# A third buffer for q and k rows, and one issuing engine, in a fused attention and MoE layer

**Trace summary.** The page is one execution under the profiler, slowest core; times in us unless marked ns, Lnnn a source line. Parts: engine busy times, 40 slices in busy tenths (PEclk is TensorE's granted clock), DMA queues, the critical chain, the costliest instruction groups (busy, mean ns, idle before and its releaser), DMA issues.

```text
span 455.5 us, 6183 instructions
## 1 busy us (share of the span) xinstructions
PE 353.4 (78%) x2172; PEld 178.8 (39%) x2172; DVE 233.8 (51%) x609; ACT 194.5 (43%) x277; POOL 114.8 (25%) x158
## 2 busy tenths in 40 slices
PE   1996962598975989599976988499928995698984
PEld 1532730244433534254434444344515442333442
DVE  5436579157742664256533664275515751477413
ACT  1874733343433344425350455044522535266830
POOL 5211563400057341400050005010310008720000
PEclk9997955578989799969995999799986999599996
DMA  6233230640035351752275425543385006620011
GB/s 194 95 44 60 26 61 1 81 58 8 0 97 76 43 47 51 110 101 81 72 143 71 141 72 108 89 110 106 88 95 104 21 13 110 171 56 3 0 47 46
DMA packets 28131, 33.02 MB, mean 72 GB/s; under 512 B 8033, under 2 KB 21537, under 8 KB 28097
## 3 DMA queue, kind: packets, MB, share of 16 engines
q1 hardware_dynamic: 21601, 25.16, 25.5%
q0 software_dynamic: 5072, 7.38, 11.5%
q10 hardware_dynamic: 1424, 0.04, 0.2%
HBM read 15.60 MB, written 4.28 MB: 44 GB/s over the span
## 4 chain that ended last, share of the span: by engine, by line
PE 55%; SPq 15%; DVE 14%; ACT 6%; DMA 5%; issue 4%; DVEq 0%; ACTq 0%
SPq L293 13%; PE ps L821 11%; PE ps L749 6%; DVE mx L1096 5%; PE ps L792 5%; PE ps L722 5%; PE ps L758 5%; ACT arena_p L640 5%; PE ps L804 4%; DMA stage<-split 3%; PE ps L680 3%; PE ps L777 2%; PE ps L699 2%; DVE w_sb L917 1%; PE ps L762 1%
## 5 line engine op out<-in xcount | busy, mean ns | idle before, releaser
L640 ACT ACTIVATE arena_p<-ps 128x1024 f32<-128x1024 f32 (+1 forms) x192 | 147.4, 811 | 125.7 <-PE ps L804 97.4
L1096 DVE TENSOR_REDUCE mx<-ps 128x1 f32<-128x512 f32 (+3 forms) x160 | 89.4, 592 | 35.0 <-PE ps L724 29.2
L821 PE MATMUL ps<-arena_p,v_full 128*32 128x512 f32 (+3 forms) x768 | 74.7, 508 | 0.6 <-ACT arena_p L640 0.6
L722 PE MATMUL ps<-stage 96*128 96x512 bf16 (+3 forms) x160 | 57.8, 399 | 13.4 <-DVE mx L1096 11.2
L792 PE MATMUL ps<-stage 98*128 98x512 bf16 (+1 forms) x192 | 54.9, 354 | 15.5 <-ACT arena_p L640 10.9
L804 PE MATMUL ps<-stage 98*128 98x512 bf16 (+1 forms) x192 | 48.8, 340 | 4.5 <-ACT arena_p L640 4.1
L301 POOL DMA_DIRECT2D stage<-split x48 | 27.0, 620 | 76.9 <-PE ps L804 65.3
L387 POOL DMA_INDIRECT wt<-xn_scratch,ids_sb x16 | 15.7, 984 | 116.7 <-PE ps L739 111.5
L645 ACT ACTIVATE small<-ps 128x176 f32<-128x176 f32 x24 | 7.6, 318 | 79.1 <-PE ps L749 79.1
L714 PE MATMUL ps<-stage 96*128 96x128 bf16 (+1 forms) x32 | 8.4, 337 | 42.0 <-DMA stage<-split 42.0
L722 PEld LDWEIGHTS ps<-stage 96*128 96x128 bf16 x160 | 16.9, 109 | 46.0 <-issue 23.3
(11 more groups left out here) (190 smaller groups left out, 466.2 us busy)
## 6 DMA issues: line engine op xcount, KB each, us to landing
w_sb<-in_w_dram SPq DMA_DIRECT2D x16, 352.0 KB
stage<-split SPq DMA_DIRECT2D x40, 96.0 KB
arena_o<-in_w_dram SPq DMA_DIRECT2D x16, 176.0 KB
stage<-split SPq DMA_DIRECT2D x40, 64.0 KB
ye_scratch<-wt SPq DMA_DIRECT2D x16, 128.0 KB, 1.8
stage<-split SPq DMA_DIRECT2D x56, 32.0 KB
acc<-in_x_dram SPq DMA_DIRECT2D x2, 512.0 KB, 4.5
wt<-in_wqkvo_dram SPq DMA_DIRECT2D x4, 256.0 KB, 6.4
```

What stands on the lines that cost most here:

```text
L640: A(to, ps[:, 1 + 2 * s:3 + 2 * s, off:CH], ACT.Exp, scale=SCALE).then_inc(done, 1)
L722: ins = M(b[:, 0:n1 - n0], lhs, ks[0:KR, pr, h, n0:n1], start=True, stop=not diag)
L821: ins = M(ps[c:c + 2 * HD, 0, off:CH], v_full[:, jb + s, g * GH + h, :], of, start=jb + s == 0, stop=end)
L1096: V.reduce_max(mx[:, it // TC, h, it % TC, pc:pc + 1], b[:, 0:n1 - n0], AX.X).then_inc(aux_free, 1)
```

**Timings so far.**

| | before |
|---|---|
| median of 3 runs | 453.52 us (452.94 to 457.52) |
| the profiled execution, its own time | 457.28 us |
| its span, first to last instruction | 455.5 us |
| TensorE matmul busy | 353.4 us (78%) |
| VectorE busy | 233.8 us (51%) |
| ScalarE busy | 194.5 us (43%) |
| GpSimd busy | 114.8 us (25%) |
| mean granted TensorE clock | 0.875 |

**Task.**

```python
x = hidden_states                         # (1, 1024, 256)
xn = layernorm(x)
q, k, v = heads(xn @ Wq.T), heads(xn @ Wk.T), heads(xn @ Wv.T)     # 16 heads of 16
scores = einsum('bhid,bhjd->bhij', q, k) / sqrt(16)
std_out = out_proj(softmax(where(causal, scores, neg)))
def splat_feats(x):                       # 8 splats a head
    diff = x[:, :, :, None, :] - positions[None, :, None]
    gauss = exp(-0.5 * sum(diff * diff, -1) / scales ** 2)
    dirp = tanh(einsum('bhsnd,hnd->bhsn', diff, dirn))
    return gauss, dirp
splat = (amp * qg) @ kg + strength * (amp * qg * qd) @ (kg * kd)
gsa_out = out_proj(softmax(where(causal, scores + sensitivity * splat, neg)))
attn = (1 - blend) * std_out + blend * gsa_out
# MoE: gate, top 2 of 16 experts, capacity 128 rows each, plus a shared expert
y = combine(silu(buf @ W1.T) * (buf @ W3.T) @ W2.T) + shared(xn)
return x + attn + y
```

**Patch.** It gives `qs` and `ks` a third buffer (`QB`), and SyncE issues one transfer of q or k rows in each of slots 0 to 11 and one of feature rows in each of slots 2 to 20. The maxima of the next group are placed in slots 0 to 20 where they stood in 5 to 19, and their shifts at 8 and 22 instead of 9 and 21. GpSimd issues no feature rows any more. In the prologue TensorE computes all features without the maxima of the first head pairs between them, the branch comes before those maxima instead of after all of them and holds a loop instead of eight copies of its body, and the order of the splitting and the engines that do its steps change: VectorE takes the third parts 0 to 3 and all remainders, GpSimd the third parts 4 to 7.

```diff
+    QB = 3
-        stage = [sb(f"stage{n}", [KS, 2, GH, T], bf16) for n in range(4)]
+        stage = [sb(f"stage{n}", [KS, QB if n < 2 else 2, GH, T], bf16) for n in range(4)]
-        SPLIT_ORDER = [(0, 0), (1, 0), (2, 0), (2, 1), (3, 0), (3, 1), (0, 1), (1, 1)]
-        LATE = (6, 7)
-        POOL_THIRDS = (1, 2, 3, 5)
+        SPLIT_ORDER = [(0, 0), (1, 0), (0, 1), (1, 1), (2, 0), (2, 1), (3, 0), (3, 1)]
+        POOL_THIRDS = (4, 5, 6, 7)
+        def rest_buf(at):
+            return rest_[:, at % 2, :] if at < 4 else arena_p[:, at - 2, :]
-        maxima = spread(max0, 5, 7) + [(9, ("shift", 0))] + spread(max1, 9, 19) + [(21, ("shift", 1))]
-        RELOAD = 21
+        maxima = spread(max0, 0, 5) + [(8, ("shift", 0))] + spread(max1, 6, 20) + [(22, ("shift", 1))]
+        N_QK, N_F = 12, 19
+        def load_qk_row(eng, g, b, j, done):
+            n, h = j // 6, j % 6 // 3
+            ...
+            eng.dma_start(stage[n][row:row + num * HD, b, h, :], src).then_inc(done, 16)
         # GpSimd, the loop over groups
-            for g in range(1, NG):
-                if g < NG - 1:
-                    pool.wait_ge(gsa_ready, g * NU)
-                    load_features(pool, g + 1, 1 - g % 2, 2, F_POOL, fp_in[1 - g % 2])
-                    load_features(pool, g + 1, 1 - g % 2, 3, F_POOL, fp_in[1 - g % 2])
         # SyncE, the loop over groups
             for g in range(NG):
-                if g < NG - 1:
-                    if g:
-                        sp.wait_ge(gsa_ready, g * NU)
-                    load_features(sp, g + 1, 1 - g % 2, 2, F_SP, f_in[1 - g % 2])
-                    load_features(sp, g + 1, 1 - g % 2, 3, F_SP, f_in[1 - g % 2])
-                    load_gaps(g + 1, 1 - g % 2)
                 for at, tasks in enumerate(PLAN[g]):
                     ...
-                    if at == RELOAD and g + 2 < NG:
-                        sp.wait_ge(std_ready, (g + 1) * NU)
-                        ...
-                        load_qk(g + 2, g % 2)
+                    if g and at == 0:
+                        sp.wait_ge(gsa_ready, g * NU)
+                    if g + 2 < NG and at < N_QK:
+                        load_qk_row(sp, g + 2, (g + 2) % QB, at, qk_in[(g + 2) % QB])
+                    if g + 1 < NG and 2 <= at < 2 + N_F:
+                        load_feature_row(sp, g + 1, (g + 1) % 2, at - 2, f_in[(g + 1) % 2])
         # TensorE, prologue
-            for n in range(n_feat):
+            for n in range(n_v):
                 prologue(n)
-            pe.wait_ge(qk_in[0], 192)
-            pe.wait_ge(consts, 1)
-            for t in max0:
-                aux(-1, t, 0)
-            for n in range(n_feat, n_v):
-                prologue(n)
-            aux(-1, ("shift", 0), 0)
-            for n in range(n_v, len(PRO)):
-                prologue(n)
-            for t in PRE1:
-                aux(-1, t, 0)
             pe.wait_ge(wide_ready, 1)
             ...
             with pe.If(needed > 0):
-                for g in range(NG):
+                with pe.Fori(0, NG) as g:
                     ...
+            pe.wait_ge(qk_in[0], 16 * N_QK)
+            for t in max0:
+                aux(-1, t, 0)
+            prologue(n_v)
+            aux(-1, ("shift", 0), 0)
+            for n in range(n_v + 1, len(PRO)):
+                prologue(n)
+            for t in PRE1:
+                aux(-1, t, 0)
         # VectorE, prologue
+            third_of(1)
-            product(0)
             rest_of(2)
             rest_of(3)
-            for t in max0:
-                aux(-1, t)
-            product(1)
+            third_of(2)
+            third_of(3)
+            product(0)
             rest_of(4)
             rest_of(5)
-            aux(-1, ("shift", 0))
-            third_of(4)
-            ...
+            product(1)
+            rest_of(6)
+            rest_of(7)
             # the branch, then:
+            for t in PRE0:
+                aux(-1, t)
+            for t in max1[0:8]:
+                aux(-1, t)
+            gate()
+            ...
```

More of the change, by code:

```diff
@@ L148, in bass_splat_attention_moe_layer @@
         ohs_ready, slots_ready, v_done = sem("ohs_ready"), sem("slots_ready"), sem("v_done")
-        first_part, squares, features, late_rest = sem("first_part"), sem("squares"), sem("features"), sem("late_rest")
+        first_part, squares, features = sem("first_part"), sem("squares"), sem("features")
         part_done = [sem(f"part_done{n}") for n in range(8)]
@@ L152, in bass_splat_attention_moe_layer @@
         xn_out, ids0_out, ids_out, ids_in = sem("xn_out"), sem("ids0_out"), sem("ids_out"), sem("ids_in")
-        qk_in = [sem(f"qk_in{n}") for n in range(2)]
+        qk_in = [sem(f"qk_in{n}") for n in range(QB)]
         f_in = [sem(f"f_in{n}") for n in range(2)]
-        fp_in = [sem(f"fp_in{n}") for n in range(2)]
         aux_full, aux_free = sem("aux_full"), sem("aux_free")
@@ L283, in shape_of @@
             return off, jb // TC == ic
[L285 to L293, removed]
@@ L295, in load_features @@
-        def load_features(eng, g, pr, n, heads, done):
-            for h in heads:
-                p0 = (g * GH + h) * NS
[L298 to L305, removed]
+        N_QK, N_F = 12, 19
@@ new lines, in load_qk_row, with load_feature_row @@
+        def load_qk_row(eng, g, b, j, done):
+            n, h = j // 6, j % 6 // 3
+            row, part, num = RUNS[j % 3]
+            head = g * GH + h
+            m, p0 = head * HD // P, head * HD % P
+            src = split[p0:p0 + HD, 0, part:part + 1, m, :].to_broadcast((HD, num, T)) if n == 0 else split[p0:p0 + HD, 1, 0:num, m, :]
+            eng.dma_start(stage[n][row:row + num * HD, b, h, :], src).then_inc(done, 16)
+        def load_feature_row(eng, g, b, j, done):
+            if j < 12:
+                h, w = j // 6, j % 2
+                row, part, num = RUNS[j % 6 // 2]
+                p0 = (g * GH + h) * NS
+                eng.dma_start(fq[row + w:row + num * HD:2, b, h, :],
+                              split[p0:p0 + NS, 2, part:part + 1, w, :].to_broadcast((NS, num, T))).then_inc(done, 16)
+            elif j < 18:
+                h = (j - 12) // 3
+                row, part, num = RUNS[j % 3]
+                p0 = (g * GH + h) * NS
+                eng.dma_start(fk[row:row + num * HD, b, h, :],
+                              split[p0:p0 + NS, 3, 0:num, :, :].rearrange("p s w t -> p (s w t)")).then_inc(done, 16)
+            else:
+                eng.dma_start(fq[KR:KS, b, :, :], gap_d[g:g + 1, :, :, :].rearrange("o s h t -> (o s) h t")).then_inc(done, 16)
@@ L345, in third_of @@
                 n, m = SPLIT_ORDER[at]
-                pool.wait_ge(late_rest if at in LATE else second_rest, at + 1 - (LATE[0] if at in LATE else 0))
+                pool.wait_ge(second_rest, at + 1)
                 pool.wait_ge(second_part, at + 1)
-                nc.gpsimd.tensor_tensor(split[:, n, 2, m, :], rest_[:, at % 2, :], split[:, n, 1, m, :],
+                nc.gpsimd.tensor_tensor(split[:, n, 2, m, :], rest_buf(at), split[:, n, 1, m, :],
                                         ALU.subtract).then_inc(part_done[at], 1)
[L351 to L356, removed]
             pool.wait_ge(xn_ready, NT)
@@ L366, in _ @@
             nc.gpsimd.tensor_copy(dump[:, :, :], iota_i[:, :, :]).then_inc(consts, 1)
[L367 to L379, removed]
+            for at in POOL_THIRDS:
                 third_of(at)
-            pool.wait_ge(std_ready, 1)
-            load_features(pool, 1, 1, 2, F_POOL, fp_in[1])
-            load_features(pool, 1, 1, 3, F_POOL, fp_in[1])
             def gather(e):
@@ L405, in _ @@
                 gather(e)
-            for g in range(1, NG):
-                if g < NG - 1:
-                    pool.wait_ge(gsa_ready, g * NU)
-                    load_features(pool, g + 1, 1 - g % 2, 2, F_POOL, fp_in[1 - g % 2])
-                    load_features(pool, g + 1, 1 - g % 2, 3, F_POOL, fp_in[1 - g % 2])
[L411 to L414, removed]
+            for e in range(XB, E):
+                pool.wait_ge(aux_full, count_of("xT", e - XB))
+                gather(e)
             for b in range(YB):
@@ L418, in _ @@
             pool.wait_ge(aux_full, count_of("sgu", NT - 1))
-            for at in LATE:
+            for at in (2, 3):
                 pool.wait_ge(part_done[at], 1)
@@ L440, in _ @@
             for t in (ks, fk):
-                sp.dma_start(t[KR:KS, :, :, :].rearrange("p r h t -> p (r h t)"), ones_b[0:64, :]).then_inc(ones_in, 16)
+                sp.dma_start(t[KR:KS, :, :, :].rearrange("p r h t -> p (r h t)"), ones_b[0:t.shape[1] * 32, :]).then_inc(ones_in, 16)
             sp.dma_start(gap_d.rearrange("g s h t -> s g (h t)"),
@@ L445, in _ @@
             sp.dma_start(xn_d.rearrange("(n p) d -> p n d", p=P), xn).then_inc(xn_out, 16)
[L447 to L452, removed]
             def shift_rows(g, ic, to):
@@ L456, in shift_rows @@
                 for h in range(GH):
```

(146 more changed lines are left out.)

**After the run.** Faster: a run takes 12.1% less time than it did.

| | before | after |
|---|---|---|
| median of the device times | 455.52 us | 401.44 us |
| lowest to highest | 452.94 to 458.52 us | 398.74 to 408.31 us |
| span of the profiled execution | 455.5 us | 397.8 us |
| TensorE matmul busy | 353.4 us | 331.2 us |
| GpSimd busy | 114.8 us | 66.2 us |

The ratio after to before is 0.879, 95% interval 0.869 to 0.890: faster by 12%. The median of before moved from 453.52 us to 455.52 us because one more run was added beside the changed kernel. A run that took over 1.5% more than the fastest of its kernel counts in the medians and ranges but in no ratio: here that is the one at 408.31 us, and the other three of the changed kernel took 398.74 to 403.27 us.

A forecast was written before the change was run, and what follows sets the result against it. It took TensorE to set the pace in head groups 1 to 6, standing still once a group for q and k rows. 453.5 - 40 (waits) - 14 (clock) - 5 (prologue) + 8 (new waits) gave 402 us, range 388 to 420.

The forecast's parts named there:

- The mechanism: Head groups 1 to 6: q and k rows loaded a group ahead through a third buffer, so TensorE's wait vanishes in six groups.
- The waits: TensorE ahead of the next group's first maxima, waiting for q and k rows: 40 us of waits counted as saved.
- The clock: TensorE's work after each stall, 4.79 us at half clock, would take about 2.4 us at full: 14 us for six groups.
- New waits: Loss of 8 us from SyncE's added transfer issues, in order behind its waits, and from maxima spread over all slots.
- some 31 us of issues a group: SyncE takes over GpSimd's transfers: about 47 issues at some 0.65 us, 31 us in a group of 40.
- the spread of the maxima: Maxima spread over all slots of a group will make small new waits, counted within the 8 us.
- The prologue: Features in one run and the branch moved gain, VectorE's takeover of thirds and remainders costs: 5 us net gain.
- The way to the other side: SyncE falls behind, feature rows land late, each group stalls 9 us, prologue loses 5 us: 460 us; slower by over 1%: 0.03.

**Why the prediction was right, and where its terms were off.**

The forecast was 402 us (its sum comes to 402.5): 453.5 less 40 for waits, 14 for the clock, 5 for the prologue, plus 8 for new waits. Measured were 401.44 us, ratio 0.879 (0.869 to 0.890). The mechanism was right; that the time came within 1 us is in part luck. The kernel before, measured again, took 455.52 us, 2.0 more than the forecast started from, and the gain was 54.1 us instead of 51. The terms below are read from one execution of each kernel, whose spans differ by 57.7 us.

**Main cause.** In six of the eight head groups TensorE stood still ahead of the first row maxima of the next group, until the q and k rows of that group had landed; they are issued a whole group earlier now. With the third buffer alone and the transfers still in one run at slot 21 the kernel took 457.6 us, as before (ratio 0.999, 0.995 to 1.003). With the third buffer and one q or k transfer in each of slots 0 to 11, and nothing else of the change, it took 404.6 us (ratio 0.886), within 1% of the full change. Filling the buffer earlier is the cause; the buffer is its condition. Over groups 1 to 6 this kernel was 53.7 us faster than before.

**The waits, 40 us forecast.** Measured 38.8 us, the six stalls of 4.3 to 8.7 us; none is left.

**The clock, 14 us forecast** for the work behind the stalls, done at half speed. After a stall of 6 us TensorE was granted 0.50 of full speed, 1.2 GHz, for some 6 us before it was back at 1.00, 2.4 GHz. In groups 1 to 6 the busy time of the same 1,501 matmuls fell from 225.6 to 209.3 us, 16.3 us, with the mean clock from 0.90 to 0.99. So each microsecond of stall cost about 1.4 where the stalls went altogether. That is no rate for a part of them: in the kernel described below whose stalls shrank from 38.8 to 22.6 us, with 2.1 to 4.9 us left in each group, the busy time fell by 1.2 us only. The Trainium skill, TensorE: Matmul & The Clock Gate, Part 1, What's actually happening, says that "the default state is throttled, and activity releases the throttle"; the trace agrees, with 0.50 behind the stall and 1.00 once TensorE had worked on.

**New waits, 8 us forecast.** TensorE waits 7.0 us in groups 2 to 4 for the last of SyncE's 19 feature transfers, issued at slot 20 behind an expert's store and weights; other idle time in the six groups grew by 1.6 us. The forecast had the amount and the engine, but not the cause: it blamed some 31 us of issues a group and the spread of the maxima. In the group that starts at 203.84 us SyncE's 46 issues came to 29.5 us of 41.8, so the total was right and left room. What costs is the last deadline: with the small row out of DRAM issued first instead of last, the wait moved to the transfer that was then last (8.0 us), and the kernel took 404.4 us, no better.

**The prologue, 5 us forecast: the term that was mis-sized.** Up to the end of group 0 the kernel gained 11.9 us (137.02 to 125.11). The first scores start 6.6 us earlier (83.31 to 76.72 us), which is what the term meant. Most of that is where the forecast saw it, at the branch: from the start of the last task for the first maxima to the first scores TensorE took 4.60 us before, with the pause of 4.33 us in it, and 0.25 us after. The pause is still there (4.82 us), but ahead of the first maxima, where ScalarE and VectorE set the pace. That reading is from the two traces; none of the prologue's edits was run alone. The other 5.3 us lie in group 0 and were not forecast. With the maxima at their old slots, everything else as changed, group 0 ended at 129.97 us, 4.9 us later, and the kernel took 407.8 us. The early maxima were said only to make small waits; in group 0 they gave time, and they gave it by the clock: for the same work up to that point, to two matmul records, TensorE was busy 91.82 us with them and 96.29 us without, at a mean clock of 0.88 against 0.84. The intervals of the two kernels' ratios just touch (0.869 to 0.890 and 0.889 to 0.899), so the size of this gain is less sure than its place.

**What the forecast did not see.** It had the stall come from late issue alone. With everything changed but the q and k issue, which went back to one run at slot 21, and with the maxima at their old slots, the kernel took 428.6 us, only 20.8 us above the same kernel with the transfers spread, and its stalls were 13.5 us and not 38.8. The other part was GpSimd's load of feature rows around the start of the group, in the same microseconds as SyncE's q and k issues: with all feature rows issued by SyncE, spread over the slots, and nothing else changed (two q and k buffers, one late run), the kernel took 438.7 us (ratio 0.956). In groups 2 to 6 SyncE's twelve issues had taken 56.0 us in all beside GpSimd's nine transfers a group, and took 39.4 us without them; the stalls went from 34.4 to 18.4 us. In group 1, where GpSimd's feature rows came later than the q and k issues in the kernel before, neither changed (9.62 and 9.82 us, 4.34 and 4.16 us). The forecast had quoted one of these issues, of 2.76 us, without asking what made it long. Each of the two cures is worth something alone (19 and 52 us) and they overlap, since the early issue takes away the whole stall. That is why the rest of the change brings nothing on top in the groups: the six of them last 233.5 us in the full change and 226.3 us with the buffer and early issue only, and the new wait of 7.0 us is of about the size of that difference. The Trainium skill, DMA: Bandwidth & Descriptors, Issuing engines are not separate DMA queues, says that transfers started by different engines run on the same 16 DMA engines and interleave, and that issuing on several only saves time on the sequencer. The traces fit the first, with the 56.0 against 39.4 us above. The same section of the Trainium skill calls the saved time usually small against the transfer; one issue of 0.59 us is small against its landing, 2.3 us from the start of the issue, but twelve late ones in a row took 7.6 us, and that is what TensorE waited for.

**The way to the other side** was that SyncE falls behind and each group stalls 9 us on its features, which would end at 460 us. It falls behind, but by 2.3 to 2.4 us in three groups.

**What to carry to other kernels.**

A further buffer gave time only once its fill was moved earlier; look at when the fill is issued, and test the two apart. Count a TensorE stall at more than its own length when the granted clock behind it is low, and read that surcharge as the difference in busy time of the same matmuls; do not count on it for a stall that only shrinks. When one queue's issues are on the way to a stall, look for one among them that is much longer than its neighbours, and at what other engines started just then. Before a run of small transfers is spread over slots in the order of one queue, look at what its last transfer stands behind and when it is used: there the new wait appears, whichever transfer it is.

**What the runs showed of the hardware.**

Transfers that GpSimd started beside SyncE's went with longer issues on SyncE's queue: over five groups, twelve q and k issues each took 10.3 to 12.7 us beside GpSimd's nine feature transfers and 7.6 to 8.9 us without. The time is lost in few issues: in one of these groups (group 2's end) most took 0.59 to 0.70 us and one 2.76 us. So SyncE's issue time is not a constant of its instruction.

The last transfer of a run of q and k rows (32 KB within SBUF) landed 2.4 us after its issue started. In the three groups where TensorE waited for them, the 8 KB out of DRAM at slot 20 took 3.0, 3.3 and 3.4 us, and the 32 KB within SBUF that stood there in the other order 3.7, 3.2 and 3.3 us. So the longer landing goes with the place, behind the expert's store and weights, and not with DRAM.
